# Spreading the parts of the queries on VectorE: six copies a layer in place of sixteen

## The diff under test

For the parts 1 and 2 (the ones VectorE copies) the loop over the four groups, with a broadcast over the terms, becomes a loop over the terms, each copy taking all 16 heads of a tile. Per layer and tile part 1 goes from four copies of 64 elements a partition to two of 128, part 2 from four copies of 32 to one of 128. ScalarE's copies of part 0 and the key copies stay as they were.

```diff
         def spread_queries(copy, n, t):
             lo, hi = ((0, 3), (3, 5), (5, 6))[n]
             dst = q_terms[:, t].rearrange("p h g (c d) -> p h g c d", d=HD)
+            if n > 0:
+                src = parts[:, n, t, 0:H1 * HD].rearrange("p (g h d) -> p h g d", g=KV, d=HD)
+                for k in range(lo, hi):
+                    last = copy(dst[:, :, :, k, :], src)
+                return last
             for g in range(KV):
                 last = copy(dst[:, :, g, lo:hi, :], parts[:, n, t, g * GH * HD:(g + 1) * GH * HD]
                             .rearrange("p (h d) -> p h d", d=HD).unsqueeze(2).broadcast_to([P, GH, hi - lo, HD]))
             return last
```

## The computation

```python
H, KVH, HD = 16, 4, 8
def global_latent_attn(x, ...):        # local_gqa_attn: the same with a window of 32
    q = split_heads(x @ wq, H)         # 16 heads of 8
    latent = x @ w_kv_down
    k = split_heads(latent @ w_k_up, KVH)
    v = split_heads(latent @ w_v_up, KVH)
    q, k = rope(q, BASE_G), rope(k, BASE_G)
    q, k = qk_norm(q), qk_norm(k)
    k, v = repeat_kv(k), repeat_kv(v)  # each key head serves 4 query heads
    return merge_heads(sdpa(q, k, v, causal)) @ wo
x = x + global_latent_attn(rmsnorm(x, norm1_w), ...)
x = x + local_gqa_attn(rmsnorm(x, norm2_w), ...)
```

## Baseline

| | before |
|---|---|
| median of 3 runs (lowest, highest) | 1038.5 us (1036.65, 1039.09) |
| profiled execution: its own time, its span | 1038.59 us, 1036.8 us |
| TensorE matmul, busy | 983.6 us (95%) |
| of it dummy matmuls of line 996 | 180.2 us |
| VectorE, busy | 753.7 us (73%), 2756 instructions |
| ScalarE, busy | 568.5 us (55%) |
| chain of waits, by engine | PE 65%, DVE 24%, issue 5%, ACT 4% |
| granted TensorE clock | 0.98 |

### Its profile

How to read it: one execution, slowest core, us unless ns; L and a number is a source line. 1 busy time by engine, 2 the same in 40 slices (tenths; PEclk the granted TensorE clock), 3 DMA queues, 4 the chain that set the end, 5 groups by cost and what they waited for, 6 DMA issues and landing times.

```text
span 1036.8 us, 20812 instructions
## 1 busy us (share of the span) xinstructions
PE 983.6 (95%) x7459; PEld 637.8 (62%) x7459; DVE 753.7 (73%) x2756; ACT 568.5 (55%) x1452; POOL 87.7 (8%) x132
## 2 busy tenths in 40 slices
PE   6779899999999999999999999999999999999996
PEld 3446567556766666566765676566765676566553
DVE  2666776788688967988698968887698866486343
ACT  4355444866266744865466736775476624562541
POOL 0111100110010101110011001010011000000000
PEclk9969989999999999999999999999999998999998
DMA  7010200020000200020002000020002000000000
GB/s 217 16 62 2 83 0 2 2 83 1 2 6 20 65 1 6 4 80 1 2 7 73 11 1 6 17 68 1 2 7 77 1 2 6 1 1 1 6 1 6
DMA packets 12461, 24.65 MB, mean 24 GB/s; under 512 B 4109, under 2 KB 9070, under 8 KB 10822
## 3 DMA queue, kind: packets, MB, share of 16 engines
q1 hardware_dynamic: 11702, 22.87, 7.1%
q10 hardware_dynamic: 656, 0.44, 0.2%
HBM read 22.12 MB, written 1.18 MB: 22 GB/s over the span
## 4 chain that ended last, share of the span: by engine, by line
PE 65%; DVE 24%; issue 5%; ACT 4%; DMA 1%; DVEq 0%; POOL 0%; ACTq 0%; POOLq 0%
PE ps L703 7%; PE ps L827 6%; PE ps L807 5%; PE ps L996 4%; PE ps L808 4%; PE ps L715 3%; PE ps L919 3%; PE ps L752 3%; PE ps L908 3%; PE ps L738 3%; PE ps L721 3%; PE ps L901 2%; PE ps L605 2%; PE ps L755 2%; DVE q_terms L434 1%
## 5 line engine op out<-in xcount | busy, mean ns | idle before, releaser
L996 PE MATMUL ps<-hide,ident_b 128*128 128x303 bf16 x1179 | 180.2, 297 | 2.8 <-DVE neg_top L1424 2.8
L996 PEld LDWEIGHTS ps<-hide,ident_b 128*128 128x128 bf16 x1179 | 110.9, 99 | 52.7 <-issue 9.6
L1193 ACT ACTIVATE pr<-ps 128x512 f32<-128x512 f32 x160 | 86.8, 595 | 33.6 <-PE ps L908 31.7
L1097 ACT ACTIVATE probs<-sc,neg_top 128x208 f32<-128x208 f32 (+1 forms) x128 | 56.6, 442 | 82.5 <-DVE neg_top L1424 82.0
L513 POOL TENSOR_TENSOR rstd<-var_e,cst 128x2 f32<-128x2 f32 x32 | 22.3, 697 | 745.3 <-DVE var_e L1300 745.3
L1107 ACT ACTIVATE probsT<-ps 128x384 f32<-128x384 f32 x96 | 47.0, 489 | 64.1 <-PE ps L738 64.0
L1424 DVE CUSTOM_DVE_ANT_0 sc<-ps,cst 128x208 f32<-128x208 f32 (+1 forms) x128 | 43.9, 343 | 45.4 <-PE ps L721 35.2
L807 PE MATMUL ps<-xfT,w 128*128 128x256 f32 x224 | 72.2, 404 | 0.3 <-DVE hid L1481 0.3
L1143 ACT ACTIVATE th<-ps 128x256 f32<-128x256 f32 x112 | 42.2, 382 | 49.3 <-PE ps L808 47.8
L808 PE MATMUL ps<-xfT,w 128*128 128x256 f32 x224 | 67.5, 383 | 0.0
L1414 DVE TENSOR_TENSOR got<-ps,rank_turn 96x512 f32<-96x512 f32 x96 | 65.3, 680 | 2.2 <-PE ps L703 2.1
(11 more groups left out here) (268 smaller groups left out, 2036.8 us busy)
## 6 DMA issues: line engine op xcount, KB each, us to landing
hot_low<-idx_dram SPq DMA_DIRECT2D x8, 1024.0 KB, 4.9
hot_high<-idx_dram SPq DMA_DIRECT2D x8, 512.0 KB, 7.1
hot_first<-idx_dram SPq DMA_DIRECT2D x8, 384.0 KB, 3.2
w<-in_w SPq DMA_DIRECT2D x3, 896.0 KB
xa<-in_x SPq DMA_DIRECT2D x8, 128.0 KB, 6.7
out<-fin SPq DMA_DIRECT2D x8, 128.0 KB, 1.8
cst<-in_consts SPq DMA_DIRECT2D x1, 378.0 KB
wpj<-in_wpj SPq DMA_DIRECT2D x1, 352.0 KB
```

Of the source, the lines that this page charges most:

```text
L996: nc.tensor.matmul(ps[:, bank, free:free + 3 * n], ident_b[:], hide[:, 0, None, 0:n].broadcast_to([P, 3, n]), start=True, stop=True)
L1097: nc.scalar.activation(probs[:, u % 2, 0:n], sc[:, u % 2, 0:n], ACT.Exp, bias=neg_top[:, u % 2:u % 2 + 1], scale=-1.0, accum_out=total[:, ...
L1193: nc.scalar.activation(pr[:, i % PRS, :], ps[:, C0 + i % 2, :], ACT.Exp, scale=SCALE1)\
```

## Measured

The edit hardly moved the run time (-0.44%).

The changed kernel takes 1034.51 us (median of 10 runs, 1032.14 to 1035.12) against 1038.32 us before (10 runs, 1035.58 to 1039.45): 3.8 us less, a ratio of 0.9956 with a 95% interval of 0.9944 to 0.9968. The profiled execution took 1034.8 us, its span is 1033.0 us.

A forecast was written before the change was run, and what follows sets the result against it. The prediction took TensorE's transposes, waiting for VectorE's last key copy, as the bound: at most 5.5 us of idle time to win, less a little for reopening waits, gives 4 us, so 1034.5 us, range 1031.8 to 1037.8.

The forecast's parts named there:

- The main cause: In front of the key and query transposes: TensorE waits for VectorE's last key copy, idle 5.5 us over sixteen layers.
- the 5.5 us that were called the most that could be won: TensorE's idle time before the transposes over all sixteen layers, taken as the whole kernel's largest possible gain.
- a row's gain: A middle row's transposes: it can win TensorE's 0.44 us of idle time, not the 0.57 us saved on VectorE.
- a little for waits that reopen behind: Unsized deduction from the 5.5 us for waits reopening behind the transposes, leaving an expected gain of 4 us.
- The price of a copy: VectorE's query copies: 138 ns per 128 elements, six taking 0.83 us in place of 1.40, 0.57 us off each layer.
- The layers: In a middle row the second layer's transposes were said to have no wait on the copies.
- most of the saving cannot reach the end: Before the transposes: eleven dummy matmuls fill TensorE's wait, leaving 0.44 us idle, so VectorE's 9 us saving mostly stays hidden.
- The way to the slower side: VectorE's strided copies leave their quick form, some 300 ns each; about 1042 us, chance 0.08 for slower by over 0.3%.

## Looking back

### Why the prediction was right, and where it was right by luck

The forecast was 1034.5 us and the kernel took 1034.51 us (3.8 us less than the 1038.32 us before). The main cause was named rightly: VectorE's copies of the query parts end on TensorE's wait in front of the key and query transposes, and the change shortens them. That wait was 5.5 us over the run and is 1.1 us after it. Two kernels with the new copies in one layer alone show the place. With them in the second layer alone, the distance between the transposes of a middle row's two layers fell from 41.8 to 42.2 us to 41.22 us. With them in the first layer alone it stayed at 41.82 to 42.19 us. Neither kernel was faster as a whole than the 1038.62 us of the kernel before in that series: 1040.52 us with the second layer alone, whose profile has three falls of TensorE's clock, and 1039.42 us with the first layer alone. So the mechanism is shown by the distances, not by those two times. The size came out by two misses that cancel.

- **The gain was larger than the 5.5 us that were called the most that could be won.** The prediction took a row's gain to be TensorE's idle time, 0.44 us. From the start of the dummies to the transposes a middle row won 0.61 us, because idle time is counted from a modelled matmul end that lies 0.16 us past the next start. Another 0.7 us over the run came off TensorE's wait for the attention output copied by VectorE, which the prediction did not have. From the first layer's transposes to the second layer's, the first six rows together won 4.10 us. The four layers of the last two rows won 0.32, 0.41, 0.73 and 0.70 us, 2.16 us in all. (The 0.32 us are 70.45 less 70.13 us on the way to the seventh row, from two profiles without a fall of the clock there: a second one of the kernel before, and the one with the new copies in the first layer alone.) The sum is about 6.3 us.
- **The clock took 2.5 us of it back in the profiled pair.** TensorE's granted clock stood at 0.50, the lower of its two levels, for 6 us on the changed kernel's way from the second row to the third (2.80 us lost) and again on the way to the seventh row (71.36 - 70.13 = 1.23 us), where the kernel before lost 73.28 - 70.45 = 2.83 us once. The changed kernel also came 1.27 us later to the first transposes: between 70 and 80 us its clock averaged 0.73, before 0.96. 2.80 + 1.23 - 2.83 + 1.27 = 2.47 us, and 6.26 - 2.47 = 3.79 us is the difference of the spans, 1036.8 - 1033.0. A second pair of profiles gives the same gain of 6.3 us, with 3.2 us taken back. What the clock cost in the executions without a profile is not shown. No term of the prediction's sum was the clock; "a little for waits that reopen behind" was taken off for another reason, and little of that shows: TensorE's wait for the first attention's probabilities went from 0.5 to 0.7 us. That the sum met the measured time is luck.
- **The price of a copy was put too high.** 138 ns was estimated for a copy of 128 elements; it measured 103 ns, and the saving was 0.69 us a layer, not 0.57. The step that failed read 0.78 us for eight copies of 64 elements from the chain of waits, which charges the last copy to its end; start to start the eight took 0.69 us, and 32 more elements cost 8 ns, not 20. This had little effect, since only the two layers of the last row use all of the saving (waits from 1.42 to 0.74 us and from 0.90 to 0.21 us). The Trainium skill (VectorE: DVE Perf Modes, "Mode 4×_2P — both tricks at once") gives four elements a cycle at 0.96 GHz for bf16 copies within SBUF, by estimate 0.26 ns an element. The (103 - 78) / 96 = 0.26 ns measured here agrees.
- **The layers were named the wrong way round.** The layer with the wait in the middle rows is the row's second one; the first has its transposes without a wait.
- **That most of the saving cannot reach the end was right.** With the copies of both query parts left out altogether, a further 9.4 us off VectorE's busy time, the kernel took 1033.05 us, a ratio of 0.9943 (0.9924 to 0.9962) against 0.9956 (0.9944 to 0.9968): the intervals overlap. But it is not that VectorE has time to spare. With 0.7 us of idle copies a layer added behind the release, the kernel went back to 1039.88 us, TensorE's wait for the experts' products rose from 0.3 to 2.3 us, and its wait for the attention output to 3.1 us.
- **The way to the slower side** (300 ns for a strided copy) did not come: 190 ns in the records, 103 ns from start to start.

What stays open is why the clock falls where it does. In the changed kernel both profiles show the fall in the same two places; in the kernel before the two profiles differ. Whether the shorter row period draws the falls, or the runs' starts do, was not told apart.

### What to carry to other kernels

When a wait of TensorE follows a string of matmuls, take its length from start to start, from the last matmul to the one that waited and again where the two run back to back; the idle column was short by over a quarter (0.44 of 0.61 us). Price a small copy from the starts of a run of copies, not from a duration or from the chain. Where the clock falls in one of two profiles and not in the other, set distances between the same places against each other and not spans: here a gain of 6.3 us stood behind a difference of 3.8. And where two engines run in near balance, a saving in front of a release is worth little more than the gap, while the same time added behind it may cost all of it.

### What the runs showed of the hardware

TensorE's clock fell to 0.50 in the middle of the run while the records show the engine without an idle gap. The eight profiles hold 16 such falls between 200 and 1000 us. Each begins close to the end of one stretch, from 0.1 us ahead of it to 2.7 us behind it: the gated network's float32 matmuls of the preceding row, some of which have a one-row operand. Timeline of TensorE after the change (start us, us, work):

```profile
401.10 0.69 PE L993 MATMUL ps<-b,ones_row 1*128 1x256 f32 x2
401.72 0.70 PE L992 MATMUL ps<-w,xcT 128*128 128x256 f32 x2
402.35 0.69 PE L993 MATMUL ps<-b,ones_row 1*128 1x256 f32 x2
402.98 0.69 PE L594 MATMUL ps<-cst,x 128*128 128x128 f32 x2
```

The last line is the first at the lower clock: 0.69 us for a pair that took 0.44 us at full clock at this place before the change. The same stretch passes without a fall in other rows of the same run, so it does not decide alone. This fall, with 26 matmuls in 6 us where there had been 53, cost 2.8 us; shorter ones cost 1.2 to 1.3 us. Runs of one kernel differ by as much as the change or more: with the new copies in the second layer alone from 1033.5 to 1045.7 us. A run's mean clock does not tell its time: the kernel before took 1035.5 to 1036.7 us in runs at 0.976 and 1038.3 to 1039.3 us in runs at 0.980.
